# Retention over 16 chunks: decays in one frame for the whole sequence, one masking operation for keys by values, state sums on GpSimd

## What was changed

The decays are now counted from the middle of the sequence instead of from the start of each chunk, so the tables hold gamma to the power of plus or minus (row - 1024), and states are added without a factor. One VectorE operation masks the keys by values of both chunks (PSUM, 128x256); the two state operations become additions on GpSimd at the head of its step (at the end of a layer a memset takes the place of the second), with four state buffers instead of two. The input `small` loses its 16 columns of decays. In VectorE's order, the masking comes ahead of the aggregation, `gated` moves into the Newton chain, and `first_scores_masked` moves ahead of `heads_normalised`. TensorE and ScalarE keep their orders; TensorE's waits count one masking per step instead of two.

```diff
@@ -21,6 +21,7 @@
 STEPS = LAYERS * GROUPS
 EPS = 1e-5
 RING = 4
+STATES = 4
 ROW = D + 1
 X_SEMS = 8
 ROWS_AHEAD = 3
@@ -54,7 +55,7 @@
                                       / np.float32(DH))).astype(np.float32)
     ang = (np.arange(T, dtype=np.float32)[:, None] * inv[None, :]).astype(np.float64)
     cos, sin = np.cos(ang), np.sin(ang)
-    i = np.arange(T) % P
+    i = np.arange(T) - T // 2
     up = gam[None, :] ** i[:, None]
     down = gam[None, :] ** (-i[:, None].astype(np.float64))
     ct = np.zeros((T, 2, HEADS, DH // 2, 2))
@@ -70,10 +71,8 @@
     hm = (head[:, None] % PER_TILE == np.arange(PER_TILE)[None, :]).astype(np.float32)
     block = (head[:, None] == head[None, :]).astype(np.float32)
     causal = (np.arange(P)[:, None] <= np.arange(P)[None, :]).astype(np.float32)
-    dec = np.repeat((gam[head] ** P)[:, None], NCH, 1)
-    dec[:, NCH - 1] = 0.0
     eye = np.eye(P, dtype=np.float32)
-    small = np.concatenate([eye, causal, block, hm, dec, routing_tables()], 1).astype(np.float32)
+    small = np.concatenate([eye, causal, block, hm, routing_tables()], 1).astype(np.float32)
     return rot, np.ascontiguousarray(small)
 
 
@@ -246,7 +244,7 @@
         th = sb("th", [P, RING, 2 * P])
         gate = sb("gate", [P, GROUPS, 2 * P])
         att = sb("att", [P, 2, HEADS, P])
-        state = sb("state", [P, 2, D])
+        state = sb("state", [P, STATES, D])
         kvm = sb("kvm", [P, 2, D])
         yT = sb("yT", [P, 2, P])
         yc = sb("yc", [P, RING, 2, D])
@@ -531,6 +529,27 @@
                                        spread(causal.unsqueeze(1), 1, HALF), ALU.mult) \
                         .then_inc(s["att_masked_rest"], 1)
 
+                def first_state(t, u, on):
+                    if on(2):
+                        g = t - 2
+                        wait(pool, s["kv_taken"], g + 1)
+                        wait(pool, s["state_ready"], 2 * g)
+                        wait(pool, s["state_read"], 2 * g - 2)
+                        pool.tensor_tensor(state[:, (2 * g + 1) % STATES], state[:, 2 * g % STATES], kvm[:, 0],
+                                           ALU.add).then_inc(s["state_ready"], 1)
+
+                def second_state(t, u, on):
+                    if on(2) and t - 2 < STEPS - 1:
+                        g = t - 2
+                        after = state[:, (2 * g + 2) % STATES]
+                        wait(pool, s["state_ready"], 2 * g + 1)
+                        wait(pool, s["state_read"], 2 * g - 1)
+                        if (g + 1) % GROUPS:
+                            pool.tensor_tensor(after, state[:, (2 * g + 1) % STATES], kvm[:, 1], ALU.add) \
+                                .then_inc(s["state_ready"], 1)
+                        else:
+                            pool.memset(after, 0.0).then_inc(s["state_ready"], 1)
+
                 def constants(t, u, on):
                     if t == 4:
                         pool.wait_ge(s["loaded_ids"], 16)
@@ -565,6 +584,8 @@
 
                 def step(t, u, on):
                     constants(t, u, on)
+                    first_state(t, u, on)
+                    second_state(t, u, on)
                     rotated(t, u, on)
                     first_masked(t, u, on)
                     second_masked(t, u, on)
@@ -594,7 +615,7 @@
                     wait(pe, s["yc_sb"], g)
                     wait(pe, s["state_ready"], 2 * g + 1)
                     for c in range(2):
-                        pe.matmul(b_y[:, c * P:c * P + P], state[:, c], qkT[:, v, 0, c], start=(c == 0), stop=False,
+                        pe.matmul(b_y[:, c * P:c * P + P], state[:, (2 * g + c) % STATES], qkT[:, v, 0, c], start=(c == 0), stop=False,
                                   skip_group_check=True).then_inc(s["state_read"], 1)
                     for c in range(2):
                         wait(pe, s["att_masked_rest"], 2 * g + c + 1)
@@ -622,7 +643,7 @@
                     if on(5):
                         g = t - 5
                         if on(2):
-                            wait(pe, s["kv_taken"], 2 * (t - 1))
+                            wait(pe, s["kv_taken"], t - 1)
                         wait(pe, s["gy_ready"], g + 1)
                         for c in range(2):
                             ins = pe.matmul(b_og[:, c * P:c * P + P], gyT[:, c],
...
@@ -822,23 +843,13 @@
                                       spread(spread(causal.unsqueeze(1).unsqueeze(1), 1, 2), 2, PER_TILE),
                                       ALU.mult).then_inc(s["att_masked"], 1)
 
-                def chunk_decay(g, c):
-                    return decay[:, bass.ds((g & (GROUPS - 1)) * 2 + c, 1)]
-
-                def keys_values(g, c):
-                    wait(dve, s["state_ready"], 2 * g + c - 1)
-                    wait(dve, s["kv_ready"], g + 1)
-                    dve.scalar_tensor_tensor(out=kvm[:, c], in0=b_og[:, c * P:c * P + P],
-                                             scalar=chunk_decay(g, c), in1=block,
-                                             op0=ALU.mult, op1=ALU.mult).then_inc(s["kv_taken"], 1)
-
-                def new_state(g, c):
-                    wait(dve, s["kv_taken"], 2 * g + c + 1)
-                    wait(dve, s["state_ready"], 2 * g + c)
-                    wait(dve, s["state_read"], 2 * g + c)
-                    dve.scalar_tensor_tensor(out=state[:, 1 - c], in0=state[:, c],
-                                             scalar=chunk_decay(g, c), in1=kvm[:, c],
-                                             op0=ALU.mult, op1=ALU.add).then_inc(s["state_ready"], 1)
+                def keys_values(t, u, on):
+                    if on(2):
+                        g = t - 2
+                        wait(dve, s["state_ready"], 2 * g)
+                        wait(dve, s["kv_ready"], g + 1)
+                        dve.tensor_tensor(kvm[:], b_og[:, 0:256].rearrange("p (c d) -> p c d", c=2),
+                                          spread(block.unsqueeze(1), 1, 2), ALU.mult).then_inc(s["kv_taken"], 1)
 
                 def gates(g, v):
                     wait(dve, s["v_sb"], g + 1)
...
@@ -1019,32 +1014,28 @@
                         pass
                     dve.wait_ge(s["rs_ready"], t + 1)
 
+                def links(newton, n):
+                    for _ in range(n):
+                        next(newton)
+
                 def step(t, u, on):
                     if t < STEPS + 1:
                         row_statistics(t, u, on)
                         head_variances(t, u, on)
+                        keys_values(t, u, on)
                         aggregated(t, u, on)
-                        first_keys_values(t, u, on)
                         newton = chain_begun(t, on)
-                        next(newton)
-                        next(newton)
-                        next(newton)
-                        next(newton)
-                        second_state(t, u, on)
-                        next(newton)
-                        next(newton)
+                        links(newton, 4)
                         block_joined(t, u, on)
-                        second_keys_values(t, u, on)
-                        first_state(t, u, on)
-                        next(newton)
+                        gated(t, u, on)
+                        links(newton, 3)
                         chain_ended(t, newton)
                         means(t, u, on)
-                        gated(t, u, on)
                         values_centred(t, u, on)
                         sin_part(t, u, on)
                         cos_part(t, u, on)
+                        first_scores_masked(t, u, on)
                         heads_normalised(t, u, on)
-                        first_scores_masked(t, u, on)
                         projection_added(t, u, on)
                         gated_values(t, u, on)
                         mlp_joined(t, u, on)
```

More of the change, by code:

```diff
@@ L105, in build @@
         stats = sb("next_stats", [P, NCH, 6])
-        small = sb("small", [P, 5 * P + PER_TILE + NCH + 2 * EXPERTS + TILES])
+        small = sb("small", [P, 5 * P + PER_TILE + 2 * EXPERTS + TILES])
         eye, causal, block = small[:, 0:P], small[:, P:2 * P], small[:, 2 * P:3 * P]
         headmask = small[:, 3 * P:3 * P + PER_TILE]
-        decay = small[:, 3 * P + PER_TILE:3 * P + PER_TILE + NCH]
         banks = ctx.enter_context(nc.psum_tensor("banks", [P, 8, 512], F32))
-        at = 3 * P + PER_TILE + NCH
+        at = 3 * P + PER_TILE
         route = {}
@@ L139, in build @@
         loaded_ffn = sem("loaded_ffn")
-        retention(nc, a, xin, resid, stats, (eye, causal, block, headmask, decay), small, banks,
+        retention(nc, a, xin, resid, stats, (eye, causal, block, headmask), small, banks,
                   loaded_x, loaded_small, ffn_w, rows_in, token_ids, loaded_ffn, rot, tables)
@@ L196, in retention @@
               token_ids, loaded_ffn, rot, tables):
-    eye, causal, block, headmask, decay = consts
+    eye, causal, block, headmask = consts
```

(2 more changed lines are left out.)

## The computation

```python
Q = _rotate((x @ Wq).reshape(B, S, H, DH), cos, sin)
K = _rotate((x @ Wk).reshape(B, S, H, DH), cos, -sin)
V = (x @ Wv).reshape(B, S, H, DH)
att = jnp.einsum('bnhd,bmhd->bhnm', Q, K) * Dm     # Dm[h, n, m] = gamma_h ** (n - m) for n >= m, else 0
Y = jnp.einsum('bhnm,bmhd->bnhd', att, V)
Y = (Y - mean(Y)) * rsqrt(var(Y) + EPS)            # of each head
Y = Y.reshape(B, S, D) * gn_s + gn_b
return swish(x @ Wg) * Y @ Wo
...
for i in range(L):                                 # 4 layers
    Yr = _retention(_layer_norm(X), ...) + X
    X = gelu(_layer_norm(Yr) @ W1[i]) @ W2[i] + Yr
```

## Baseline

| | |
|---|---|
| runs | 591.1 us median of 3 (587.41 to 593.54) |
| profiled execution | span 588.1 us from its first to its last instruction |
| busy over the span | TensorE 528.0 us (90%), VectorE 493.4 (84%), ScalarE 362.9 (62%), GpSimd 214.6 (36%) |
| stretch 110 to 230 us (steady retention), busy in its halves of 60 us | TensorE 59.84 and 60.00, VectorE 56.08 and 56.01, ScalarE 50.37 and 49.26, GpSimd 27.21 and 25.58 |
| stretch 20 to 60 us (first steps), busy in its halves of 20 us | TensorE 16.29 and 16.55, VectorE 16.93 and 18.68 |
| granted TensorE clock | 1.00 in every stretch up to 290 us, 0.96 from there to the end |
| VectorE, 128x256 addition of PSUM and SBUF (L979), in 110 to 230 us | 424 ns each |

### Its profile

How to read it: one execution, slowest core, us unless ns; L and a number is a source line. 1 busy time by engine, 2 the same in 40 slices (tenths; PEclk the granted TensorE clock), 3 DMA queues, 4 the chain that set the end, 5 groups by cost and what they waited for, 6 DMA issues and landing times. The chain is left out here.

```text
span 588.1 us, 14041 instructions
## 1 busy us (share of the span) xinstructions
PE 528.0 (90%) x4404; PEld 414.8 (71%) x4404; DVE 493.4 (84%) x1816; ACT 362.9 (62%) x831; POOL 214.6 (36%) x224
## 2 busy tenths in 40 slices
PE   0788899999999999999989997996499999897994
PEld 0656788878888888888877564994255777456992
DVE  6799999999999999999887787788958999993663
ACT  2577887887887887887767494686143310122860
POOL 2343543534534534534540073573200000072761
PEclk9999999999999999999999899899699999998998
DMA  8969999993000000000000311323000000012315
GB/s 307 366 191 181 183 184 178 187 179 58 2 2 2 2 3 2 2 2 3 2 1 2 116 47 56 94 62 99 0 0 1 2 1 1 1 51 60 100 56 161
DMA packets 61129, 43.29 MB, mean 74 GB/s; under 512 B 4640, under 2 KB 58272, under 8 KB 60800
## 3 DMA queue, kind: packets, MB, share of 16 engines
q1 hardware_dynamic: 56160, 35.42, 30.0%
q0 software_dynamic: 2496, 5.13, 2.6%
q10 hardware_dynamic: 2400, 1.84, 1.0%
HBM read 18.38 MB, written 24.01 MB: 72 GB/s over the span
## 5 line engine op out<-in xcount | busy, mean ns | idle before, releaser
L550 POOL TENSOR_TENSOR qk<-cosq,sinq 128x512 f32<-128x512 f32 x32 | 44.0, 1376 | 166.1 <-DVE cosq L870 166.1
L530 POOL TENSOR_TENSOR att<-att,small 128x512 f32<-128x512 f32 x64 | 80.3, 1275 | 6.7 <-ACT att L360 6.7
L1234 POOL DMA_INDIRECT rows_back<-ffn_yt,ffn_front x46 | 47.1, 1024 | 41.2 <-DVE ffn_yt L1585 39.9
L368 ACT ACTIVATE xz<-resid,nmr,rs 128x128 f32<-128x128 f32 x128 | 53.0, 481 | 13.0 <-DVE nmr L932 12.9
L1414 PE MATMUL banks<-ffn_xtT,ffn_wt 128*128 128x128 f32 x368 | 51.4, 285 | 2.0 <-DVE ffn_hr L1579 1.9
L1414 PEld LDWEIGHTS banks<-ffn_xtT,ffn_wt 128*128 128x128 f32 x368 | 47.0, 200 | 2.9 <-ACT ffn_wt L1261 2.1
L820 DVE TENSOR_TENSOR att<-banks,small 128x512 f32<-128x512 f32 x64 | 43.9, 686 | 2.2 <-PE banks L589 1.0
L1086 PE MATMUL banks<-small 128*128 128x512 f32 (+1 forms) x74 | 31.7, 547 | 13.1 <-POOL osc_taps L1657 11.5
L1225 POOL DMA_INDIRECT rows_in<-ffn_front,ffn_slot x32 | 31.7, 989 | 29.7 <-DVE ffn_slot L1497 20.8
L1217 POOL MEMSET ffn_all_one<- 128x8 f32 x2 | 0.2, 105 | 106.2 <-POOLq L1649 83.8
L360 ACT ACTIVATE att<-banks 128x512 f32<-128x512 f32 x64 | 38.3, 603 | 0.2 <-PE banks L589 0.2
(11 more groups left out here) (260 smaller groups left out, 1446.9 us busy)
## 6 DMA issues: line engine op xcount, KB each, us to landing
rows_in<-zero_rows SPq DMA_DIRECT2D x16, 1032.0 KB, 18.9
shared_tab<-in_rot SPq DMA_DIRECT2D x3, 1024.0 KB, 12.7
routed_sb<-in_routed SPq DMA_DIRECT2D x1, 3072.0 KB, 11.9
ffn_front<-rows_in SPq DMA_DIRECT2D x46, 64.5 KB, 1.8
ffn_yg<-rows_back SPq DMA_DIRECT2D x8, 256.0 KB, 4.0
shared_tab<-in_rot ACTq DMA_DIRECT2D x1, 1024.0 KB, 10.0
w<-in_W SPq DMA_DIRECT2D x2, 512.0 KB, 7.3
times<-in_times SPq DMA_DIRECT2D x1, 1024.0 KB, 5.1
```

What stands on the lines that cost most here:

```text
L368: ins = act.activation(xz[:, n], resid[:, (g % GROUPS) * 2 + n % 2], ACT.Identity, scale=rs[:, n:n + 1], bias=nmr[:, n:n + 1])
L530: pool.tensor_tensor(att[:, c, HALF:HEADS], att[:, c, HALF:HEADS], spread(causal.unsqueeze(1), 1, HALF), ALU.mult) \
L550: pool.tensor_tensor(qk[:, v].rearrange("p a b c -> p (a b c)"), cosq[:].rearrange("p a b -> p (a b)"), sinq[:].rearrange("p a b -> p (a b ...
L1234: pool.indirect_dma_start(rows_back, bass.IndirectOffsetOnAxis(ap=token, axis=0), yt[:, j % RING], None).then_inc(stored[j % RING], 16)
```

## On the chip

The kernel now needs 0.61% more time.

The changed kernel takes 593.86 us (median of 22 runs, 590.73 to 596.90), the kernel before 590.1 us (22 runs, 587.41 to 593.54): a ratio of 1.0061, 95% interval 1.0042 to 1.0080. It is slower by 0.6%, 3.6 us.

The account below looks back on a forecast made before the run. It took TensorE, not VectorE, to set the pace in the retention stage, so only the first steps would gain: 591.1 - 2.5, about 588.5 us, with 582 to 596 us in 8 of 10 cases.

Parts of the forecast that it names:

- the steady steps are TensorE's and ScalarE's, not VectorE's: Some 25 steady retention steps: TensorE busy 60.00 of 60 us, never waiting for VectorE; work taken off VectorE becomes idle time.
- the new order would cost nothing: Scores masked before the heads' normalisation on VectorE: no term in the sum 591.1 - 2.5, only a named risk.
- a way to the slower side: Normalisation (0.42 us) between scores and gate: 0.3 us delay in 26 steps, about 597 us; slower by over 1% given 0.18.
- 0.07 us between the gate's end and the turning: Steady step before the change: gate ended at 185.41 us, TensorE's turning of rows, which waits for it, began at 185.48.
- 0.94 us a step off VectorE: VectorE's retention step of 8.8 us: four operations of 1.36 us go, one masking of about 0.42 comes, 0.94 us less.
- The gain in the first steps: First steps, TensorE's 4 waits for the gate, 4.8 us together: most of 0.94 us back each, about 2.5 us.
- contention with GpSimd: New additions beside VectorE's Newton chain may shrink the gain; in the drain a 22-column operation took 0.87 us beside GpSimd masking.

## Looking back

### Why the prediction missed

The prediction was 588.5 us, a gain of 2.5; the kernel lost 3.6. The time lies within the stated 582 to 596 us, but on the other side of the kernel before.

**What it got right: the steady steps are TensorE's and ScalarE's, not VectorE's.** It said that what is taken from VectorE in a step would only become idle time there. With the changed kernel's masking and additions kept and only the order of the normalisation and the first masking of scores put back, gates were 8.83 us apart, as before the change, and VectorE stood idle 0.33 us a step for the scores, where it had been 0.05 us.

**The step that failed: that the new order would cost nothing.** The change also moved the first masking of scores ahead of the heads' normalisation on VectorE. The prediction named this as a way to the slower side, with 0.3 us a step and about 597 us (by its own sum 588.5 and 26 times 0.3, which is 596.3), but left it out of the sum that gave its forecast. It is the main cause of the outcome. With the normalisation put back ahead of the first masking of scores, the kernel took 588.66 us beside 590.51 of the kernel before (ratio 0.9974); with it behind, 593.86 beside 590.1 (1.0061). With nothing but this order changed in the kernel before, it took 598.09 us beside 590.51 (1.0154). The order works in two ways:

- In the steady steps VectorE is early and waits for the scores. The old order used that wait for the normalisation; the new order puts it behind, on the way scores, masking, normalisation, residual, gate, rows' turning on TensorE. From the scores' start to the gate's end took 2.96 us instead of 2.75, the turning began 3.02 us after the scores' start instead of 2.91, and the step took 8.90 us instead of 8.83. The prediction's 0.3 us was four times too much. The normalisation's 0.42 us became 0.21 at the gate, since the residual had had to wait for TensorE's projection anyway (in the kernel before the projection ended at 202.20 us and the residual began at 202.24). And the prediction read 0.07 us between the gate's end and the turning from one unusual step; in 21 of the 22 steps from the 9th gate to the 30th the turning began 0.16 us after the gate's end, so TensorE had about 0.1 us to spare.
- In the first steps VectorE is late. The new order lets the normalisation start while GpSimd forms the rotation sum, and both read two tensors of SBUF: it took 1.11 us instead of 0.42, and ended 0.28 us after GpSimd. In the old order it starts first, and GpSimd's sum takes 1.38 to 1.40 us instead of 1.27, for which no wait is listed in the steady stretch. The Trainium skill, "SBUF — State Buffer", section "Who interferes with whom", states: "A DVE instruction with two SBUF inputs contends with a GpSimd instruction that reads SBUF". The trace agrees, with 1.11 us against 0.42. The masking of scores, which reads one of its inputs from PSUM, kept its 0.69 us when it started inside the same sum (at 186.67 us, in a sum from 186.03 to 187.30).

**The term that was too large: 0.94 us a step off VectorE.** The prediction took durations from each other, four operations of together 1.36 us less one of 0.42. From a step's first row statistics to the first product of its rotation, where all of these stand, VectorE took 4.61 us before and 4.34 after: the relief was 0.27 us a step. One reason is that three of the four operations that went had stood between dependent links and overlapped them: links followed each other by 0.21 us, with a state operation of 0.35 us between them by 0.39. The other is that the two operations at the head of the chain, beside GpSimd's additions, became longer (169 to 249 ns, 182 to 299); with the additions cut from 128 to 8 columns the stretch took 4.22 us.

**The gain in the first steps was smaller and did not come where it was expected.** The prediction expected 2.5 us there, from four waits of TensorE for the gate that would each give back most of 0.94 us. With the order put back these four waits were no shorter, 5.3 us against 4.8 before:

```profile
PE banks L698 <- DVE gate L856: 5.3, 4, 2.2
```

In both kernels VectorE itself waited for ScalarE's tanh ahead of these gates (1.9 us in four waits before, 1.7 in three with the order put back). The ninth gate still came 0.56 us earlier than before the change, a lead won between the third gate and the sixth, and the whole kernel gained 1.5 us (590.51 times 0.0026; the interval allows 0.2 to 2.9). With the new order, the ninth gate came 2.24 us later.

**What it looked for in the wrong place: contention with GpSimd.** It feared for the Newton chain beside the new additions. Two operations there did lengthen, but with the additions cut to 8 columns they were back at 182 and 191 ns, and the kernel still lost (ratio 1.0047), with a step of 8.90 us. The costly meeting was with the rotation sum, which had been there all along.

**The granted clock.** In the changed kernel's trace TensorE idled 1.93 us ahead of a transpose at 60.93 us, and from 61.3 to 64.5 us the granted clock was 0.56 of full speed; from the rows' turning to the MLP's first matmul TensorE took 4.52 us (61.26 to 65.78), against 2.92 before (60.98 to 63.90). So 1.6 of the 2.24 us stand in that stretch. All four traces with the new order in the first steps have such a stretch between 50 and 65 us, and none of the three with the old order there has one. That the longer waits bring it on is what these seven traces suggest; no run held the clock fixed, so it is not shown. The order can't be the only thing that does: two of the four have one more such stretch between 20 and 32 us, ahead of the first normalisation (about 41 us), where the order makes no difference. In the steady stretch the clock was 1.00 in both kernels, so the loss there is not the clock's.

What stays open is the exact share of first and later steps. With the new order in the first eight steps alone the ratio was 1.0018 (0.9992 to 1.0044), in the later ones alone 1.0034 (1.0010 to 1.0057); both intervals are about three times as wide as the difference between them.

### What to carry to other kernels

When an engine that is not the bottleneck is relieved, it arrives early, and the order of its operations matters anew: what needs no waiting belongs ahead of the operation that will wait, and not behind it on the way to the bottleneck. A reorder that rides along with a saving deserves a line of its own in the sum, by the rows of the engine that waits at the end of that way, and by several steps, since one step can be unusual. Price an operation that stands in a chain by how much later the next link starts and not by its duration: here 0.18 us and not 0.35. And look at which operation of the other engine each moved one will stand beside: here one with two SBUF inputs, started inside a GpSimd sum, ended 0.28 us after the end of that sum.

### What the runs showed of the hardware

A VectorE operation of 128x256 with both inputs in SBUF took 0.42 us alone; started 0.43 to 1.05 us after the start of a GpSimd addition of 128x512, it took 1.12 to 0.51 us and ended 0.27 to 0.30 us after the addition, in five kernels. The other way round, GpSimd's addition took 1.38 to 1.40 us instead of 1.27. Dependent VectorE operations of 128x22, of 0.18 us each, started 0.21 us apart, and with an independent one of 0.35 us between them 0.39 us apart. GpSimd's addition of 128x128 took 456 to 483 ns and that of 128x8 still 202 ns.
